# Key and query parts loaded as whole rows, with the second half's loads moved into the next body

**Profile.** One profiled execution on the slowest core, in us unless ns is written; L12 is line 12 of the kernel. 1 busy time (PEld: TensorE's weight loads), 2 busy tenths in 40 slices (PEclk: granted clock), 3 DMA queues, 4 the chain that ended last, 5 costly groups with the idle time before them and its releaser, 6 DMA issues. The chain is left out here.

```text
span 3833.9 us, 82812 instructions
## 1 busy us (share of the span) xinstructions
PE 3435.9 (90%) x31648; PEld 1410.7 (37%) x31648; DVE 2352.5 (61%) x4263; ACT 2282.9 (60%) x4426; POOL 753.5 (20%) x675
## 2 busy tenths in 40 slices
PE   0899999999999997389999999989999999978999
PEld 0233333333333334223333333333333333325665
DVE  1687877778787836275555565645555565605555
ACT  0187877778787895216566666656666665762222
POOL 2122111222111102322221221222122122000000
PEclk7599999999999998658899999989999998998999
DMA  4433434333333300252434443233434423101000
GB/s 92 69 63 78 69 67 77 65 65 80 69 74 69 53 2 6 69 111 48 81 56 73 81 75 63 68 70 62 71 78 80 63 62 61 25 3 35 6 5 9
DMA packets 117021, 225.56 MB, mean 59 GB/s; under 512 B 18505, under 2 KB 65017, under 8 KB 116634
## 3 DMA queue, kind: packets, MB, share of 16 engines
q1 hardware_dynamic: 114074, 207.58, 29.1%
q10 hardware_dynamic: 2560, 12.58, 1.7%
HBM read 158.56 MB, written 48.63 MB: 54 GB/s over the span
## 5 line engine op out<-in xcount | busy, mean ns | idle before, releaser
L516 ACT ACTIVATE probs<-a_scores 128x512 f32<-128x512 f32 (+1 forms) x3328 | 1806.8, 597 | 617.5 <-PE a_scores L343 563.2
L621 DVE CUSTOM_DVE_ANT_1 a_masked<-a_rowmax,a_mbias 128x802 bf16<-128x802 f32 x1024 | 996.7, 992 | 743.6 <-PE a_rowmax L374 742.8
L616 DVE TENSOR_REDUCE a_mx<-a_rowmax 128x1 f32<-128x802 f32 x1024 | 986.1, 990 | 332.0 <-PE a_rowmax L374 320.8
L374 PE MATMUL a_rowmax<-kx,qx 49*128 49x401 bf16 x4096 | 1043.6, 360 | 115.3 <-PEq L367 84.6
L343 PE MATMUL a_scores<-qx,kx 52*128 52x256 bf16 (+1 forms) x6656 | 1049.8, 282 | 77.9 <-issue 43.9
L355 PE MATMUL a_pv<-probs,vx 128*9 128x256 f32 (+1 forms) x13344 | 1079.4, 397 | 0.5 <-ACT probs L516 0.2
L343 PEld LDWEIGHTS a_scores<-qx,kx 52*128 52x128 bf16 (+1 forms) x6656 | 399.2, 98 | 764.1 <-issue 352.0
L332 PE MATMUL a_scores<-a_mbiasT,ident_bf 64*64 64x512 bf16 x1536 | 326.9, 415 | 61.8 <-ACT probs L516 39.9
L374 PEld LDWEIGHTS a_rowmax<-kx,qx 49*128 49x128 bf16 x4096 | 293.3, 97 | 221.5 <-issue 100.3
L355 PEld LDWEIGHTS a_pv<-probs,vx 128*9 128x9 f32 (+1 forms) x13344 | 199.1, 89 | 472.6 <-issue 348.9
L334 PE MATMUL a_scores<-a_mbiasX,ident_bf 64*64 64x512 bf16 x1536 | 326.8, 419 | 0.0
(11 more groups left out here) (137 smaller groups left out, 2295.9 us busy)
## 6 DMA issues: line engine op xcount, KB each, us to landing
kx<-key_parts SPq DMA_DIRECT2D x768, 100.1 KB
key_parts<-a_kparts SPq DMA_DIRECT2D x32, 1200.8 KB, 5.7
a_ctxT<-in_ctxT SPq DMA_DIRECT2D x32, 800.5 KB, 4.4
a_mask_in<-in_mask SPq DMA_DIRECT2D x16, 1601.0 KB, 20.4
qx<-query_parts SPq DMA_DIRECT2D x768, 16.0 KB
a_mbiasX<-a_mbiasT ACTq DMA_DIRECT2D x32, 384.0 KB, 7.4
a_keep<-key_mask SPq DMA_DIRECT2D x16, 400.2 KB, 5.8
query_parts<-a_qparts SPq DMA_DIRECT2D x32, 192.0 KB, 2.1
```

The costliest lines, as they stand in the source:

```text
L374: mm = nc.tensor.matmul(rowmax[k % 2][:, 512 * c:512 * c + RMW], qx[at:at + MAX_ROW, nxt, p, qt * P:(qt + 1) * P], kx[at:at + MAX_ROW, nxt ...
L516: nc.scalar.activation(probs[0:w, u % NPB, :], scores[bank][0:w, :], ACT.Exp, scale=SCALE)\
L616: nc.vector.tensor_reduce(mx[:, qt, j, p, half:half + 1], src, AX.XY, ALU.max)\
L621: nc.vector.tensor_tensor_reduce(masked[:, k % 2], src, over, 1.0, LOWEST, ALU.add, ALU.max, mx[:, qt, j, p, half:half + 1]).then_inc(rm_f ...
```

**Timings so far.**

- median of 3 runs: 3810.37 us (3806.54 to 3845.78)
- the profiled execution's own time: 3835.74 us, span 3833.9 us
- TensorE busy: 3435.9 us (90%)
- VectorE / ScalarE / GpSimd busy: 2352.5 / 2282.9 / 753.5 us
- granted TensorE clock, whole span: 0.908
- the same, 120 to 1500 us (first attention): 0.93
- the same, 1860 to 3290 us (second attention): 0.92
- the same, 3290 to 3834 us (experts): 0.97, DMA share 0.04
- the same, in the four stretches of 6 us from 662 us: 0.70, 0.50, 0.50, 0.88
- moved by SyncE's queue: 207.58 MB in 114074 packets

**Task.**

```python
x = x + tanh(g_xattn[0]) * L0_xattn(layernorm(x), ctx, ctx, mask_BxS2, ...)     # softmax((q Wq+bq)(k Wk+bk)^T / sqrt(8)) (v Wv+bv) Wo + bo
x = x + tanh(g_ffn[0])   * L0_ffn(layernorm(x), ...)
x = x + tanh(g_xattn[1]) * L1_xattn(ctx, ctx, layernorm(x), mask_Bx1xSxS2, ...)  # query = layernorm(x)
x = x + tanh(g_ffn[1])   * L1_ffn(x, ...)                                        # 8 experts, top 2
```

**Modification.** The scratch of the key parts gets the layout [half of the heads, part, channel, pair, key], so that one row of `kx` for four pairs (4 x 1601 bf16, 12.8 KB) lies in one piece; the parts of keys are loaded in runs of 3, 2 and 1 parts at once, in three transfers in place of six. The query scratch holds all six copies in the order of the rows, so that one transfer loads 48 rows. To have the heads' channels in that order, the columns of `wq` and `wk` (and the biases) are permuted when they are loaded. In the steady bodies the loads of half 1 leave the body's end: the next body issues them behind the transfers of the maximum's parts, and the mask's load comes behind them.

```diff
-K_PARTS = (0, 1, 0, 1, 2, 0)
-Q_PARTS = (0, 0, 1, 1, 0, 2)
-NPROD = len(K_PARTS)
+RUNS = ((0, 3, 0), (3, 2, 1), (5, 1, 2))
+NPROD = sum(n for _, n, _ in RUNS)
...
-        PARTS_IN = 16 * (4 * NPROD + (2 if first else 0))
+        PARTS_IN = 16 * 2 * (len(RUNS) + (2 if first else 1))
...
-                for w, name in ((wq, "wq"), (wk, "wk"), (wv, "wv"), (wo, "wo")):
+                for w, name in ((attn[:, 0, :], "wq"), (attn[:, 1, :], "wk"), (wv, "wv"), (wo, "wo")):
                     sp.dma_start(w[:, :], d[name]).then_inc(loaded, 16)
...
+                for w, i in ((wq, 0), (wk, 1)):
+                    nc.vector.tensor_copy(w[:, :].rearrange("i (c p) -> i c p", p=HP),
+                                          attn[:, i, :].rearrange("i (p c) -> i c p", p=HP))
...
+                if first:
+                    for c in range(2 * DH):
+                        act.dma_start(bq[HP * c:HP * (c + 1), :], d["bq"].rearrange("(p c) o -> c p o", c=2 * DH)[c],
+                                      allow_slow_non_contiguous=True)\
+                            .then_inc(biases_in, 16)
...
-            def load_parts(half):
+            def load_parts(of, at, half):
                 ps = slice(4 * half, 4 * half + 4)
                 for j in range(2):
-                    for i in range(NPROD):
-                        rows = slice(64 * j + i * DH, 64 * j + (i + 1) * DH)
-                        sp.dma_start(kx[rows, par, ps, :],
-                                     kscr[par, K_PARTS[i], ps, DH * j:DH * (j + 1), :].rearrange("p e k -> e p k"))\
-                            .then_inc(parts_in[par][half], 16)
-                        sp.dma_start(qx[rows, par, ps, :],
-                                     qscr[par, Q_PARTS[i], ps, DH * j:DH * (j + 1), :].rearrange("p e q -> e p q"))\
-                            .then_inc(parts_in[par][half], 16)
+                    for i, n, _ in RUNS:
+                        rows = slice(64 * j + i * DH, 64 * j + (i + n) * DH)
+                        sp.dma_start(kx[rows, of, ps, :].rearrange("r p k -> r (p k)"),
+                                     kscr[of, j, 0:n, :, ps, :].rearrange("s e p k -> (s e) (p k)"))\
+                            .then_inc(parts_in[of][half], 16)
+                    sp.dma_start(qx[64 * j:64 * j + BIAS_ROW, of, ps, :].rearrange("r p q -> r (p q)"),
+                                 qscr[of, j, :, :, ps, :].rearrange("i e p q -> (i e) (p q)"))\
+                        .then_inc(parts_in[of][half], 16)
...
+            if exp:
+                stage_maxima(1)
+                place_maxima(par, 1)
+            if late:
+                load_parts(nxt, b + 1, 1)
             if prep and not first:
                 sp.wait_ge(mask_used, 1)
                 sp.sem_inc(mask_used, -1)
                 sp.dma_start(mask_in[:, :, :], d["mask"][bass.ds(b + 2, 1)]
                              .rearrange("a (t p) k -> p (a t) k", p=P)).then_inc(mask_landed, 16)
-            if exp:
-                stage_maxima(1)
-                place_maxima(par, 1)
             if prep:
                 sp.wait_ge(qsplit, 1)
                 sp.sem_inc(qsplit, -1)
-                sp.dma_start(qscr[par].rearrange("s p c q -> (p c) s q"), qparts[:, :, :]).then_inc(staged, 16)
+                for j in range(2):
+                    for i, n, q in RUNS:
+                        sp.dma_start(qscr[par, j, i:i + n].rearrange("i e p q -> (e p) i q"),
+                                     qparts[64 * j:64 * j + 64, q:q + 1, :].broadcast_to([64, n, S]))\
+                            .then_inc(staged, 16)
                 sp.wait_ge(ksplit, 1)
                 sp.sem_inc(ksplit, -1)
-                sp.dma_start(kscr[par].rearrange("s p c k -> (p c) s k"), kparts[:, :, :]).then_inc(staged, 16)
+                for j in range(2):
+                    sp.dma_start(kscr[par, j].rearrange("s e p k -> (e p) s k"), kparts[64 * j:64 * j + 64, :, :])\
+                        .then_inc(staged, 16)
...
             if exp:
                 sp.wait_ge(half_done, 1)
             if prep:
-                load_parts(0)
+                load_parts(par, b + 2, 0)
                 if not exp:
-                    load_parts(1)
+                    load_parts(par, b + 2, 1)
...
             if exp:
                 sp.wait_ge(half_done, 2)
                 sp.sem_inc(half_done, -2)
-                if prep:
-                    load_parts(1)
...
         def whole_of_loads(eng, body):
             for b, flags in before:
-                body(b % 2, b=b, more=1, **flags)
+                body(b % 2, b=b, more=1, late=0, **flags)
+            body(0, b=0, more=1, late=0, **steady)
             with eng.Fori(0, (B - 4) // 2) as i:
-                for par in range(2):
-                    body(par, b=i * 2 + par, more=1, **steady)
+                for k in (1, 2):
+                    body(k % 2, b=i * 2 + k, more=1, late=1, **steady)
...
-        kscr = nc.dram_tensor("key_parts", [2, 3, HP, 2 * DH, S2], BF16, kind="Internal").ap()
-        qscr = nc.dram_tensor("query_parts", [2, 3, HP, 2 * DH, S], BF16, kind="Internal").ap()
+        kscr = nc.dram_tensor("key_parts", [2, 2, 3, DH, HP, S2], BF16, kind="Internal").ap()
+        qscr = nc.dram_tensor("query_parts", [2, 2, NPROD, DH, HP, S], BF16, kind="Internal").ap()
```

More of the change, by code:

```diff
@@ L181, in attention @@
         bias_ready = sem("bias_ready")
+        biases_in = sem("biases_in")
         rows_kept = sem("rows_kept")
@@ L235, in _ @@
                     sp.dma_start(bvc[:, :], d["bv"].rearrange("(p o) -> p o", o=1)).then_inc(loaded, 16)
-                    sp.dma_start(bq[:, :], d["bq"]).then_inc(loaded, 16)
-                    sp.dma_start(bk[:, :], d["bk"]).then_inc(loaded, 16)
-                    n = 4
-                for w, name in ((wq, "wq"), (wk, "wk"), (wv, "wv"), (wo, "wo")):
+                    n = 2
+                for w, name in ((attn[:, 0, :], "wq"), (attn[:, 1, :], "wk"), (wv, "wv"), (wo, "wo")):
                     sp.dma_start(w[:, :], d[name]).then_inc(loaded, 16)
@@ L279, in _ @@
                     nc.vector.memset(bias[:], 0.0)
-                    dve.wait_ge(loaded, 16 * 10)
+                    dve.wait_ge(loaded, 16 * 8)
                     dve.drain()
@@ L297, in _ @@
             def _(act):
-                act.wait_ge(loaded, 16 * (10 if first else 6))
+                if first:
[3 more added lines that the diff above has]
+                            .then_inc(biases_in, 16)
+                        act.dma_start(bk[HP * c:HP * (c + 1), :], d["bk"].rearrange("(p c) o -> c p o", c=2 * DH)[c],
+                                      allow_slow_non_contiguous=True)\
+                            .then_inc(biases_in, 16)
+                act.wait_ge(loaded, 16 * (8 if first else 6))
                 nc.scalar.activation(tgate[:, :], gate[:, :], ACT.Tanh).then_inc(tgate_ready, 1)
+                if first:
+                    act.wait_ge(biases_in, 16 * 4 * DH)
             @block.gpsimd
@@ L711, in pool_body, with sp_body @@
                 pool.drain().then_inc(mask_used, 1)
-        def sp_body(par, exp, mx_on, prep, vals, epi, b, more):
+        def sp_body(par, exp, mx_on, prep, vals, epi, b, more, late):
             nxt = 1 - par
@@ L734, in place_maxima @@
                                  .rearrange("(s p) q -> s p q", s=3)).then_inc(max_in, 16)
-            def load_parts(half):
+            def load_parts(of, at, half):
                 ps = slice(4 * half, 4 * half + 4)
                 for j in range(2):
-                    for i in range(NPROD):
-                        rows = slice(64 * j + i * DH, 64 * j + (i + 1) * DH)
-                        sp.dma_start(kx[rows, par, ps, :],
-                                     kscr[par, K_PARTS[i], ps, DH * j:DH * (j + 1), :].rearrange("p e k -> e p k"))\
-                            .then_inc(parts_in[par][half], 16)
-                        sp.dma_start(qx[rows, par, ps, :],
-                                     qscr[par, Q_PARTS[i], ps, DH * j:DH * (j + 1), :].rearrange("p e q -> e p q"))\
-                            .then_inc(parts_in[par][half], 16)
+                    for i, n, _ in RUNS:
[6 more added lines that the diff above has]
+                        .then_inc(parts_in[of][half], 16)
                     if first:
[L748 to L751, removed]
+                        row = 64 * j + BIAS_ROW
+                        sp.dma_start(kx[row:row + 1, of, ps, :],
+                                     bscr[bass.ds(at, 1), :].unsqueeze(1).broadcast_to([1, 4, S2]))\
+                            .then_inc(parts_in[of][half], 16)
             if not exp and not mx_on and prep:
@@ L768, in sp_body @@
                 sp.sem_inc(qsplit, -1)
-                sp.dma_start(qscr[par].rearrange("s p c q -> (p c) s q"), qparts[:, :, :]).then_inc(staged, 16)
+                for j in range(2):
[3 more added lines that the diff above has]
```

(20 more changed lines are left out.)

**Outcome.** The kernel now needs 3.1% less time.

The changed kernel takes 3709.2 us (median of 4 runs, 3698.14 to 3721.0) against 3827.54 us for the kernel before (median of 4 runs, 3806.54 to 3845.78): a ratio of 0.9693, 95% interval 0.9618 to 0.9768, so 3.1% faster. The profiled execution after took 3698.14 us (before: 3835.74 us).

What follows compares the result with a forecast made beforehand. TensorE was taken to bound both attention layers, losing time in stalls and a lower clock at the loop's edge. Savings of 50 (waits), 60 (clock) and 25 us (prologues), less 15 added, gave 120 us: 3690 us, range 3590 to 3790.

Steps and rivals of the forecast that it cites:

- its two largest terms: Both attention layers: some 50 us saved in stalls at the jumps, and 60 us from the clock staying up there.
- What bounded it: Both attention layers: TensorE bounds, almost gapless in steady bodies, losing at the loop's edge by stalls and a clock of 0.50.
- The place: Loop's edge, both attention layers: 74 us of stalls, about one per iteration, shortened to 1.6 us each by a quiet queue.
- The fetch behind data transfers: Loop's jumps: stalls read as instruction fetch, slowed by transfers in flight, the second half's loads and the first layer's context.
- The loads' duration: Steady bodies: 48 loads become 16, and an estimated 22 us per half becomes about 10.
- The sum of the waits: Two wait names in the attention layers: of 74 us, 14 stalls of 1.6 us remain, saving some 50 us.
- The clock: Behind the jumps: if it stays up, each saves about 8.5 us more, up to 120 us; half counted, 60.
- The prologues: Two prologues: the first row maximum waits 84.6 us for both halves' loads; about 25 us of that goes.
- 15 us added for bias loads and copies: Added work: 32 tiny bias loads, wider query stores and copies in the prologue cost about 15 us.
- The way to a slower end: First-layer bodies: half 1 late if loads still take 22 us; some 11 us in 14 bodies, about 3890 us in all.

**Why the time fell: right in sum, wrong in place.**

The kernel is 3.1% faster, 3709.2 against 3827.5 us, because its key and query parts are loaded as rows of 12.8 KB in 16 transfers per body in place of 48 small ones. With the rows alone, in the old order of the queue, the kernel took 0.975 of the time before (0.9694 to 0.9806). The order alone, with the old small loads, made it slower: 1.0238 (1.0177 to 1.0299). What the order adds to the rows, 0.975 to 0.9693, is not outside the two intervals. The largest piece of it: in the second attention layer TensorE stopped seven times for want of instructions, 31.8 us with the lower clock behind each stop, because the packet with its next instructions came late behind these loads and the mask; with the rows it comes in time. Whether the fewer transfers or the larger pieces bring this, and what part the new stores have in it, was not separated.

The prediction had added up 120 us less, and the medians fell by 118.3 us. That the sum is so near is in good part luck, since its two largest terms were forecast for the jumps and came from other places, as the points below show.

In what follows a body is the work on one batch, of which the loop holds two; half 1 is the second half of a body's key and query parts; a jump is the loop's branch back.

- **What bounded it: TensorE, by stalls and the clock behind them. Right.** Of the 137.6 us by which the profiled span fell (the medians differ by 118.3), 62.0 are idle time of TensorE and 75.6 busy time of the same matmuls at a higher mean clock (0.908 to 0.934).
- **The place: stalls at the loop's edge, which go when the jump meets a quiet queue. Wrong.** The prediction took 74 us of waits of two names (a semaphore instruction at the body's head, and "issue") for one stall per jump in both layers, and forecast 1.6 us per jump as in the expert layer. Only 18.5 us of the 74 were at jumps, those of the first layer, and there the stall stayed: 17.9 us in six, with the DMA share at 0.02 to 0.04 in the changed kernel. At the second layer's jumps, which stand in rows that the forecast did not count, TensorE lost 30.7 us in six before and 28.1 after. What went was another stop that the wait view files under "issue" as well: in the second body of each iteration of the second layer, some 20 us into it, always between the same two instructions, 31.8 us in seven. There TensorE ran out of instructions: the packet of the instruction queue landed 0.6 to 6.7 us after the last piece of work before the stop had begun, while the loads of half 1 and the mask filled the DMA engines, and TensorE went on 1.3 to 1.7 us after each landing. With whole rows at the same place in the queue the packet lands 1.4 to 3.3 us ahead of that piece, and there is no stop. The second layer gives 110.6 of the 137.6 us, and 93.1 of these come with the rows alone. The place could have been read before: the timeline of one such stop shows that it is not at a jump.
- **The fetch behind data transfers: right as a mechanism, and not a matter of bytes or of full engines alone.** Transfers that nothing needed, put at the front of the second layer's bodies, lengthened the second stop behind the jumps from 12.2 to 34.3 us in six (3738.0 us in all); but four copies of 1.6 MB in the second bodies, at a DMA share of 1.0 and some 270 GB/s, brought the packet 2 to 6 us later than in the changed kernel and caused no stop there (3704.9 us). Behind the small loads with the mask, at as full engines but about 90 to 110 GB/s, it came 10 to 16 us later. Why the old loads hold up a packet longer was not tried. The Trainium skill, "Runtime: NRT & Kernel Launch", section "Instruction fetch mechanics", says that instructions are fetched in blocks of 16 KiB through a DMA queue while the current block runs, that the cost of a block's edge is mostly hidden, and that a taken branch to a target outside the current two blocks forces a fetch before execution can go on. The trace agrees on the block (272 packets of q8 carry 4.46 MB, 16.4 KB each) and on the branch (3.0 us per jump of the first layer with quiet engines); that the block's edge is hidden did not hold in the kernel before, with up to 7.2 us.
- **The loads' duration, 22 us to about 10. Nearly right:** about 13 us, at 109 to 112 GB/s where it had been 64 to 67. The 217 GB/s that the estimate leaned on were not such loads: that stretch carried a store of key parts and a load of the key mask, and the loads themselves reach half of it.
- **The sum of the waits, 50 us less. Right in size, by luck:** the two names together fell from 74.1 to 27.7 us, 46.4 us, but only 0.6 us of that came at jumps, where all of it was forecast. 11.7 us of it was no fetch but one wait in the first body, for the transfers of the row maximum, and that one is gone with the rows alone too.
- **The clock, 60 us of a possible 120, as the jumps no longer stall. Near in size, wrong in place:** busy time fell by 75.6 us, 73.0 of it in the second layer, where the stops within the bodies went. Behind the jumps the clock still falls to 0.50.
- **The prologues, 25 us less, and 15 us added for bias loads and copies. Both too large:** the first row maximum's wait fell by 8.4 us (84.6 to 76.2), and the first row maximum starts 4.2 us earlier than before, added work included. In the first prologue the loads are issued 3.8 us later than before (66.5 to 70.3 us), behind the wider stores.
- **The way to a slower end: half 1 too late for the row maximum if its loads still take 22 us. Right as a condition.** With the new order and the old loads exactly this came: twelve waits of 2.5 us each in the first layer, the lower clock behind them, 93.6 us more in that layer, and 3926.7 us in all, where the prediction had said 3890. Its price of 11 us a body was a little high (93.6 us over twelve waits is 7.8 us), and the 75 us that it took as saved elsewhere did not come. The faster rows are what makes the later start harmless: in the changed kernel the row maximum's wait for half 1 is not among TensorE's waits.

What stays open: how much of the changed kernel's last 0.6% is the order's. By the traces the order gives 18.0 us in the first and 17.5 us in the second layer on top of the rows (1280.6 to 1262.6 and 1629.3 to 1611.8), but that is one execution of each, and four executions of the changed kernel spread over 23 us. The waits behind the jumps fit it: the second layer's second stop is 30.2 us in six with the rows alone and 12.2 us with the order as well.

**What to carry to other kernels.**

Split an idle time by place before you name its cause: a stop named "issue" that stands at the same instruction in every iteration, with no semaphore beside it, calls for a look at when the instruction queue's packets land; here one had landed 1.3 to 1.9 us before each such stop ended. A transfer that nobody waits for can still cost TensorE twice, once when its instructions come late and again at the lower clock behind the stop; here faster rows cured it, and a later start of slow ones only moved it. Moving loads later in a queue is safe only as far as their own duration leaves room, so shorten them first.

**What the runs showed of the hardware that was not expected.**

A stall of only about 3 us at each jump was followed by a fall of the granted clock to 0.50, the lower of its two levels, in both kernels (in the kernel after, one jump's stall of 3.2 us ends at 485.2 us, and the clock is 0.50 from 485.3 to 491 us), and so was the shortest of the seven stops, 1.4 us (0.50 from 1849 to 1854 us in the kernel before). The share of busy DMA engines says little of how long an instruction packet is held up: at a share of about 1.0 it came 2 to 6 us later behind copies that moved 271 GB/s, and 10 to 16 us later behind loads that moved about 90 to 110 GB/s, each against the same packet of the changed kernel.
